# First normalisation kept in each block's own step, and an expert stage that only subtracts the mean before its matrix product

## The chip, the cores and the metric

The kernel runs on one core of one Trainium2 chip. The metric is the device time of one execution in microseconds (us); before the change it is 215.67 us, the median of 3 runs (215.56 to 215.81). Five engines work side by side on one core and meet only at semaphores: TensorE (PE in the rows; PEld is its weight load), VectorE (DVE), ScalarE (ACT), GpSimd (POOL) and SyncE (SP), which here only issues transfers.

## The reference

Two layers on x of 64 sequences x 64 positions x 256 channels, in fp32. The first is a WKV recurrence over the positions whose keys are the layer-normalised x and whose values are a second input; the second sends every token to the best of 8 experts.

```python
def _layernorm(x, axis=-1, eps=1e-05):
    m = jnp.mean(x, axis=axis, keepdims=True)
    v = jnp.var(x, axis=axis, keepdims=True)
    return (x - m) / jnp.sqrt(v + eps)
...
            def step(carry, kv_t):            # _wkv, per sequence and channel
                p, q, o = carry
                kt, vt = kv_t
                no = jnp.maximum(o, u + kt)
                A = jnp.exp(o - no)
                E = jnp.exp(u + kt - no)
                y = (A * p + E * vt) / (A * q + E)
...
        logits = jnp.einsum('th,eh->te', x, router_w)          # expert layer, x already normalised
        top_vals, top_idx = jax.lax.top_k(logits, TOP_K)
        top_w = jax.nn.softmax(top_vals, axis=-1)
        expert = top_idx[:, 0]
        weight = top_w[:, 0]
        gate = jnp.einsum('th,eih->eti', x, gate_w)
        up = jnp.einsum('th,eih->eti', x, up_w)
        act = jax.nn.silu(gate) * up
        out_e = jnp.einsum('eti,ehi->eth', act, down_w)
...
    x = x + _L0_xattn_ref(64, 64, 256, L0_xattn_w, L0_xattn_u, _layernorm(x, axis=-1), ctx_2048)
    x = x + _L0_ffn_ref(_layernorm(x, axis=-1), L0_ffn_router_w, L0_ffn_gate_w, L0_ffn_up_w, L0_ffn_down_w)
```

## The kernel before

The 4096 tokens pass through three stages.

**First stage, 0 to about 86 us.** Eight blocks of 512 tokens. Every engine has a function `step(t, s)`, called for s = 0, 1, 2, ..., and does in step s one part of each of several blocks: block s is normalised and turned to channels, block s-1 goes through the two scans, block s-2 is divided, block s-3 gets its router logits and is turned back to rows, block s-4 is stored. The order within an engine is the order of the calls in its `step`. One block's path is: VectorE takes mean and variance (`stats1`, lines 901 and 905); ScalarE makes 1/sqrt(var+eps) from a logarithm and an exponential (`ln1`, `get_rstd1`); VectorE makes the shift (`shift1`, tile nmr, line 912); ScalarE normalises three of four sub-blocks and GpSimd the last (`normalise` line 560, `normalise_last` line 432); TensorE transposes (`to_channels`, line 729); ScalarE takes exp(k) (`exp_k`, line 506) and exp(k+u) (`exp_ku`, line 511); VectorE scans exp(k) (sk) and GpSimd's product exp(k)*v (sv), both line 921; GpSimd adds the denominator (line 422), ScalarE inverts it by Ln and Exp (519, 525), TensorE adds up the numerator (`read_out`, 717 and 718), VectorE multiplies the two (`divide`, tile yt, line 931), and GpSimd adds x (`residual`, line 412; for the last two blocks VectorE does half of it, `add_half`, line 942).

The normalisation (statistics, rstd, shift, xn) of blocks 0 to 3 stands in the block's own step. From AHEAD = 3 on it stands one step earlier: step 3 takes its own block and then block 4 as well, step 4 takes block 5, and so on, so that step 7 has no normalisation. `first_best` picks each token's best expert in five short VectorE instructions that each wait for the one before (965 to 970); it runs for 16 columns of tokens inside step 7 between the two halves of `divide`, for 8 columns after `add_half(LATE)`, and twice for 4 columns at the end (LATE is block 6, FINAL is block 7).

**Second stage, to about 99 us.** VectorE and TensorE turn the choices into a table: 39 tiles of 128 rows, each tile of one expert. GpSimd waits for the table.

**Third stage, the expert tiles.** GpSimd gathers tile n's rows by an indirect transfer (line 467). VectorE takes the mean and variance (`moments` 1091, `join` 1098), then `normalise3` writes ng = (x - mean)*rstd (1141) and z = (second best logit's difference)*rstd (1144). TensorE transposes ng (783), ScalarE copies it out of PSUM (623), TensorE multiplies by the expert's gate and up weights (807), ScalarE takes SiLU of the gate half (630) and the tanh of z/2 (632), VectorE multiplies SiLU by the up half (`hidden`, tile hh, 1152), TensorE transposes (818), ScalarE copies (646), TensorE multiplies by the down weights (827), VectorE weighs and adds x (`finish`, tile ob, 1167), GpSimd scatters (473). TensorE's step n is: transpose tile n+2, gate and up of tile n+1, transpose hidden of tile n, down of tile n-1.

rstd of tiles 0, 1 and 2 is made by ScalarE (`first_rstd`, a Ln and an Exp each, after which the SiLU table is loaded, line 660). All others come from VectorE alone: one chain of 11 short instructions (`with_eps`, `root_seed`, and three turns of `root_square`, `root_times`, `root_better`, lines 1105 to 1128) for a group of tiles; the groups are tile 3, tiles 4 and 5, tiles 6 and 7, and then fours. VectorE's order for the first tiles is written out by hand (lines 1229 to 1293); from tile 7 on `step3(n)` repeats.

## Time and profile before

| | us |
|---|---|
| median of 3 runs | 215.67 |
| the profiled execution | 215.06 |
| its span | 213.0 |
| busy: PE, DVE, POOL, ACT | 171.2, 170.3, 139.1, 109.4 |
| first gather issued | 98.59 |
| gather of tile 0 landed, statistics start | 101.59 |
| last PE work ends | 208.4 |

The profiled execution is 0.6 us below the median, and its span leaves out 2.06 us around it. The shares of busy time say little here, since the three stages have different limits: VectorE has most of the first, TensorE all of the third from about 128 us on, where its busy time is the whole of the stretch.

### The profile page before, as it was taken

The numbers are of one execution on the slowest core, as the hardware profiler recorded it, in microseconds if no ns is written. First come the engines' busy times: TensorE is split into PE (matmuls) and PEld (weight loads), VectorE is DVE, ScalarE is ACT, GpSimd is POOL, SyncE is SP. The second block draws the span as 40 slices with busy tenths as digits, with TensorE's granted clock in tenths as the row PEclk, the third lists the DMA queues.
The fourth block names the chain that finished last, engine by engine and source line by source line (L and its number), as shares of the span: only waits on it lengthen the run. The fifth ranks groups of instructions, "written<-read, shape, count | busy, mean of one in ns | idle before, by whom it ended". The sixth has DMA issues, their size and how long they took to land.

```text
span 213.0 us, 3791 instructions
## 1 busy us (share of the span) xinstructions
PE 171.2 (80%) x824; PEld 120.5 (57%) x825; DVE 170.3 (80%) x618; ACT 109.4 (51%) x296; POOL 139.1 (65%) x141
## 2 busy tenths in 40 slices
PE   0329689499986989622499889999999999999991
PEld 0224366358645467521256557777777777777770
DVE  2999998899999886794689899987978786867431
ACT  3578794998997643420353323444344344434430
POOL 1196994998997972004777777777777777443335
PEclk9999999669999699655569999999999999999999
DMA  6678446876839979591344333323333244211110
GB/s 179 190 267 294 139 158 202 251 240 206 298 92 334 280 203 269 157 283 34 102 108 113 110 102 100 100 86 103 98 102 101 80 98 119 77 38 49 51 41 0
DMA packets 20731, 31.16 MB, mean 146 GB/s; under 512 B 2558, under 2 KB 14342, under 8 KB 20712
## 3 DMA queue, kind: packets, MB, share of 16 engines
q1 hardware_dynamic: 16520, 21.24, 31.7%
q0 software_dynamic: 3744, 9.47, 15.6%
q10 hardware_dynamic: 448, 0.23, 0.4%
q8 instruction: 7, 0.11, 0.2%
q14 instruction: 12, 0.10, 0.2%
HBM read 22.41 MB, written 9.44 MB: 150 GB/s over the span
## 4 chain that ended last, share of the span: by engine, by line
PE 52%; DVE 31%; issue 7%; ACT 5%; DMA 3%; POOL 1%; SPq 1%; DVEq 0%; ACTq 0%; POOLq 0%
PE bank L807 18%; PE bank L827 14%; DVE sv L921 5%; PE bank L717 4%; PE bank L718 4%; PE bank L818 3%; DVE six L901 3%; PE bank L783 3%; DVE sk L921 3%; PE bank L687 2%; DVE six L1091 2%; DVE ng L1141 2%; DMA shared<-x 1%; DMA shared<-x_rows,get_id 1%; ACT shared L560 1%
## 5 line engine op out<-in xcount | busy, mean ns | idle before, releaser
L467 POOL DMA_INDIRECT shared<-x_rows,get_id x39 | 37.8, 969 | 27.3 <-DVE get_id L1071 15.7
L807 PE MATMUL bank<-wgu,ngt 128*128 x156 | 55.4, 479 | 0.0
L473 POOL DMA_INDIRECT out<-ob,put_id x39 | 39.3, 1008 | 24.0 <-DVE ob L1167 16.4
L827 PE MATMUL bank<-wdn,hht 88*128 x156 | 40.1, 380 | 0.0
L807 PEld LDWEIGHTS bank<-wgu,ngt 128*128 128x128 f32 x156 | 27.6, 197 | 9.8 <-issue 1.9
L630 ACT ACTIVATE sg<-bank 128x176 f32<-128x176 f32 x39 | 12.4, 317 | 33.1 <-PE bank L807 33.0
L827 PEld LDWEIGHTS bank<-wdn,hht 88*128 88x128 f32 x156 | 26.5, 190 | 2.3
L623 ACT ACTIVATE ngt<-bank 128x256 f32<-128x256 f32 x39 | 15.0, 384 | 24.8 <-PE bank L783 24.1
L1152 DVE TENSOR_TENSOR hh<-bank,sg 128x176 f32<-128x176 f32 x39 | 13.2, 339 | 17.1 <-ACT sg L630 17.0
L729 PE MATMUL bank<-kc,shared 128*128 128x128 f32 x64 | 11.6, 333 | 17.9 <-ACT shared L560 15.5
L783 PE MATMUL bank<-kc,ng 128*128 128x128 f32 x78 | 16.0, 287 | 9.1 <-DVE ng L1141 9.0
L400 POOL TENSOR_TENSOR ev<-shared 128x512 f32<-128x512 f32 x16 | 20.0, 1273 | 3.4 <-ACT shared L506 3.4
L717 PE MATMUL bank<-ev,diag 128*128 128x512 f32 x32 | 19.2, 687 | 3.2 <-DVE sv L921 2.9
L412 POOL TENSOR_TENSOR x2t<-yt,shared 128x512 f32<-128x512 f32 x14 | 17.7, 1278 | 6.1 <-DVE yt L931 5.9
L729 PEld LDWEIGHTS bank<-kc,shared 128*128 128x128 f32 x64 | 9.0, 171 | 19.8 <-issue 10.7
L1167 DVE SCALAR_TENSOR_TENSOR ob<-bank,wt,shared 128x256 f32<-128x256 f32 x39 | 18.5, 475 | 2.0 <-PE bank L827 2.0
L422 POOL TENSOR_TENSOR eb<-eb,sk 128x504 f32<-128x504 f32 x16 | 19.8, 1261 | 0.0
L921 DVE TENSOR_TENSOR_SCAN sk<-bank,shared 128x512 f32<-128x512 f32 x16 | 18.7, 1201 | 0.8 <-ACT shared L506 0.8
L783 PEld LDWEIGHTS bank<-kc,ng 128*128 128x128 f32 x78 | 11.0, 147 | 14.7 <-DVE ng L1141 10.8
L1141 DVE TENSOR_SCALAR ng<-shared,mv,rstd 128x256 f32<-128x256 f32 x39 | 17.5, 448 | 2.0 <-ACT rstd L640 1.2
L921 DVE TENSOR_TENSOR_SCAN sv<-bank,ev 128x512 f32<-128x512 f32 x16 | 18.6, 1203 | 0.0
L1091 DVE BATCH_NORM_STATS2 six<-shared 128x6 f32<-128x256 f32 x39 | 16.2, 416 | 2.3 <-DMA shared<-x_rows,get_id 2.3
(103 smaller groups left out, 311.2 us busy)
## 6 DMA issues: line engine op xcount, KB each, us to landing
x_rows<-row SPq DMA_DIRECT2D x8, 528.0 KB, 5.5
shared<-ctx_t SPq DMA_DIRECT2D x8, 512.0 KB, 5.5
shared<-x_t SPq DMA_DIRECT2D x8, 512.0 KB, 4.4
shared<-x SPq DMA_DIRECT2D x7, 512.0 KB, 3.6
wgu<-gate_up_t SPq DMA_DIRECT2D x8, 352.0 KB, 5.9
wdn<-down_t SPq DMA_DIRECT2D x8, 176.0 KB
shared<-x_rows,get_id POOLq DMA_INDIRECT x39, 2.8
out<-ob,put_id POOLq DMA_INDIRECT x39, 2.5
```

The costliest lines, as they stand in the source:

```text
L400: nc.gpsimd.tensor_tensor(ev[h][:, g, :], ek[h][:, g, :], vt[h][:, g, :], ALU.mult).then_inc(ev_ready[h], 1)
L422: nc.gpsimd.tensor_tensor(now, now, by_seq(sk[h][:, g, :])[:, :, 0:T - 1], ALU.add)\
L467: pool.indirect_dma_start(out=xg[:, n, :], out_offset=None, in_=scratch, in_offset=bass.IndirectOffsetOnAxis(ap=get_id[:, n:n + 1], axis=0 ...
L473: pool.indirect_dma_start(out=out, out_offset=bass.IndirectOffsetOnAxis(ap=put_id[:, n:n + 1], axis=0), in_=ob[n % 4][:, :], in_offset=Non ...
L717: nc.tensor.matmul(num_ps[g][:, :], diag[:, g, :], ev[h][:, g, :], start=True, stop=False)
L729: last = nc.tensor.transpose(kt_ps[g][:, j * P:(j + 1) * P], xn[h][:, j, g * P:(g + 1) * P], ident)
L783: last = nc.tensor.transpose(ngt_ps[k % 2][:, g * P:(g + 1) * P], ng[k][:, g * P:(g + 1) * P], ident)
L807: last = nc.tensor.matmul(gu_ps[k % 2][:, 0:2 * I], ngt[k][:, g, :], wgu_flat[:, g, bass.ds(at, 2 * I)], start=(g == 0), stop=(g == G - 1))
L827: last = nc.tensor.matmul(o_ps[k % 2][:, 0:C], hht[k][:, a, :], wdn_flat[:, a, bass.ds(at, C)], start=(a == 0), stop=(a == 1))
L921: vec.tensor_tensor_scan(state[h][:, g, :], decay_ps[g][:, :], data[h][:, g, :], 0.0, ALU.mult, ALU.add).then_inc(done[h], 1)
L1091: vec.bn_stats(six3[:, at, :], xg[:, n, 0:C]).then_inc(six3_ready, 1)
L1141: vec.tensor_scalar(ng[k][:, :], xt_[:, 0:C], mv3[:, at, 0:1], rstd3[:, at:at + 1], ALU.subtract, ALU.mult).then_inc(ng_ready[k], 1)
```

## The change

First stage: the constant AHEAD and all that hangs on it go away. Every block's statistics, rstd, shift and xn stand in its own step, on VectorE, ScalarE and GpSimd; ScalarE normalises before it copies the first rows out, as it did before only in steps 1 to 3. `first_best` no longer runs in step 7; what it did there joins the next call, which now takes 24 columns. Third stage: `centre` writes ng = x - mean, which needs no rstd; z moves into a function of its own, `lead_of`, one tile nearer to its use; SiLU takes rstd as its scale, and `hidden` multiplies by rstd as well. ScalarE's `first_rstd` is gone, its table load stands right after the table stage, and the groups of the Newton chain are tiles 0 and 1, tiles 2 and 3, and then fours. Of VectorE's written-out order of the first tiles only a few lines are shown.

```diff
             def step(t, s):                      # ScalarE
-                if s <= AHEAD:
-                    coming = t
-                else:
-                    coming = next2(t) if active(s, -1) else None
+                coming = t if active(s, 0) else None
...
-                if coming and s <= AHEAD:
+                if coming:
                     normalise(coming)
                 if active(s, 3):
                     evacuate(before3, 0)
-                if coming and s > AHEAD:
-                    normalise(coming)
-                if s == AHEAD:
-                    ln1(next2(t))
-                    get_rstd1(next2(t))
-                    normalise(next2(t))
...
+            nc.scalar.preload_act_table(ACT.Silu)
...
-            def silu(t):
+            def silu(t, at):
                 i, k = t
+                wait(act, z_ready[k], i + 1)
                 wait(act, gu_ready[k], i + 1)
                 wait(act, hh_ready[k], i)
-                nc.scalar.activation(sg[k][:, :], gu_ps[k % 2][:, 0:I], ACT.Silu).then_inc(sg_ready[k], 1)
-                wait(act, z_ready[k], i + 1)
+                nc.scalar.activation(sg[k][:, :], gu_ps[k % 2][:, 0:I], ACT.Silu, scale=rstd3[:, at:at + 1])\
+                    .then_inc(sg_ready[k], 1)
                 nc.scalar.activation(th[k][:, :], z[k][:, :], ACT.Tanh, scale=0.5).then_inc(th_ready[k], 1)
...
             def step(t, s):                      # VectorE
                 before = back(t, 1, 2)
-                if s == AHEAD + 1:
-                    keep_logits(back(t, 4, 2))
-                    shift1(t)
-                if s <= AHEAD:
+                if active(s, 0):
                     stats1(t)
-                elif active(s, -1):
-                    stats1(next2(t))
-                if active(s, 4) and s > AHEAD + 1:
+                if active(s, 4):
                     keep_logits(back(t, 4, 2))
...
-                    divide(back(t, 2, 2), (0,))
-                    if s == BLOCKS - 1:
-                        dve.wait_ge(logit_read[0], 2)
-                        dve.wait_ge(logit_read[1], 2)
-                        first_best(0, 4 * JT)
-                    divide(back(t, 2, 2), (1,))
+                    divide(back(t, 2, 2))
                 scan(before, sv, ev, ev_ready, sv_ready)
-                if s == AHEAD:
-                    stats1(next2(t))
...
-            first_best(4 * JT, NT - 2 * JT)
+            first_best(0, NT - 2 * JT)
...
-            def normalise3(n):
+            def centre(n):
+
                 i, k = n // 4, n % 4
...
+                dve.wait_ge(mv3_ready, n + 1)
                 wait(dve, ngt_tr[k], i)
-                xt_ = xg[:, n, :]
-                vec.tensor_scalar(ng[k][:, :], xt_[:, 0:C], mv3[:, at, 0:1], rstd3[:, at:at + 1],
-                                  ALU.subtract, ALU.mult).then_inc(ng_ready[k], 1)
+                vec.tensor_scalar_sub(ng[k][:, :], xg[:, n, 0:C], mv3[:, n % SLOTS, 0:1]).then_inc(ng_ready[k], 1)
+
+            def lead_of(n):
+
+                i, k, at = n // 4, n % 4, n % SLOTS
+                dve.wait_ge(root_step, ROOT_STEPS * (group_of(n) + 1))
                 wait(dve, th_ready[k], i)
...
-                vec.tensor_tensor(hh[k][:, :], gu_ps[k % 2][:, I:2 * I], sg[k][:, :], ALU.mult).then_inc(hh_ready[k], 1)
+                vec.scalar_tensor_tensor(out=hh[k][:, :], in0=gu_ps[k % 2][:, I:2 * I], scalar=rstd3[:, at:at + 1],
+                                         in1=sg[k][:, :], op0=ALU.mult, op1=ALU.mult).then_inc(hh_ready[k], 1)
...
+            look(0)
+            centre(0)
+            look(1)
+            centre(1)
+            first_turn(0, 2)
```

VectorE, steps 3 and 4 of the first stage, before the change: from the sv scan of step 3 to that of step 4 (the digit behind a name is the buffer; six11, mv11 and nmr11 belong to an odd block, six10 to an even one).

```order
L921 SCALAR_TENSOR_TENSOR sv0<-bank6,ev0 128x512
L901 BN_STATS six10<-shared 128x6 x4
L905 BN_AGGR mv10<-six10 128x2 x4
L949 COPY logit<-bank7 128x32
L912 SCALAR_TENSOR_TENSOR nmr10<-mv10,rstd10 128x4
L901 BN_STATS six11<-shared 128x6 x4
L905 BN_AGGR mv11<-six11 128x2 x4
L921 SCALAR_TENSOR_TENSOR sk1<-bank3,shared 128x512
L912 SCALAR_TENSOR_TENSOR nmr11<-mv11,rstd11 128x4
L931 TENSOR_TENSOR yt0<-bank4,eb0 128x8x63
L921 SCALAR_TENSOR_TENSOR sv1<-bank3,ev1 128x512
```

The same place after the change.

```order
L895 SCALAR_TENSOR_TENSOR sv0<-bank6,ev0 128x512
L875 BN_STATS six10<-shared 128x6 x4
L879 BN_AGGR mv10<-six10 128x2 x4
L923 COPY logit<-bank7 128x32
L895 SCALAR_TENSOR_TENSOR sk1<-bank3,shared 128x512
L886 SCALAR_TENSOR_TENSOR nmr10<-mv10,rstd10 128x4
L905 TENSOR_TENSOR yt0<-bank4,eb0 128x8x63
L895 SCALAR_TENSOR_TENSOR sv1<-bank3,ev1 128x512
```

The second set of statistics (six11, block 5) and the shift ahead of it have left this step; block 4's shift now stands behind the sk scan of block 3, as it does in every later step.

VectorE, the first expert tiles, before the change (from tile 2's statistics to tile 0's hidden product).

```order
L1091 BN_STATS six3<-shared 128x6
L1098 BN_AGGR mv3<-six3 128x2
L1141 TENSOR_SCALAR ng2<-shared,mv3,rstd3 128x256
L1144 TENSOR_SCALAR z2<-shared,rstd3 128x1
L1105 TENSOR_SCALAR var3<-mv3 128x1
L1111 TENSOR_SCALAR rstd3<-var3 128x1
L1117 SCALAR_TENSOR_TENSOR root3<-rstd3 128x1
L1152 TENSOR_TENSOR hh0<-bank2,sg0 128x176
```

The same stretch after the change, from tile 1's centring on.

```order
L1096 TENSOR_SCALAR ng1<-shared,mv3 128x256
L1065 TENSOR_SCALAR var3<-mv3 128x2
L1071 TENSOR_SCALAR rstd3<-var3 128x2
L1096 TENSOR_SCALAR ng2<-shared,mv3 128x256
L1096 TENSOR_SCALAR ng3<-shared,mv3 128x256
L1103 TENSOR_SCALAR z0<-shared,rstd3 128x1
L1103 TENSOR_SCALAR z1<-shared,rstd3 128x1
L1065 TENSOR_SCALAR var3<-mv3 128x2
L1111 SCALAR_TENSOR_TENSOR hh0<-bank2,rstd3,sg0 128x176
```

All of ng0 to ng3 now stand ahead of z0, and a whole Newton chain for two tiles, with the first turn of the next, stands ahead of the first hidden product.

## Rows read from the trace of the kernel before

**Rows 1.** Windows: busy us of each engine in one step of the first stage and two stretches of the third, granted clock, DMA.

```profile
core 0: us, PE busy (x) PEld busy (x) DVE busy (x) ACT busy (x) POOL busy (x), PEclk, DMA share, GB/s
46.76:54.63 7.87, 7.87 (x44) 5.39 (x43) 7.77 (x23) 6.97 (x16) 6.90 (x7) 1.00 0.69 227
101.60:128.20 26.60, 22.14 (x83) 13.79 (x84) 23.23 (x110) 10.47 (x36) 20.20 (x22) 0.83 0.40 107
128.20:208.40 80.20, 80.15 (x387) 59.42 (x385) 60.21 (x286) 33.51 (x127) 52.23 (x53) 1.00 0.28 82
```

**Rows 2.** Timeline of VectorE, step 5: start, us, line, [idle before].

```profile
42.36 2.33 DVE L921 TENSOR_TENSOR_SCAN sv<-bank,ev 128x512 f32<-128x512 f32 x2
44.60 1.38 DVE L901 BATCH_NORM_STATS2 six<-shared 128x6 f32<-128x256 f32 x4
...
46.76 2.32 DVE L921 TENSOR_TENSOR_SCAN sk<-bank,shared 128x512 f32<-128x512 f32 x2
48.99 0.14 DVE L912 SCALAR_TENSOR_TENSOR nmr<-mv,rstd 128x4 f32<-128x4 f32 x1
...
50.23 2.33 DVE L921 TENSOR_TENSOR_SCAN sv<-bank,ev 128x512 f32<-128x512 f32 x2
```

**Rows 3.** Timeline of VectorE, step 4.

```profile
34.64 0.16 DVE L912 SCALAR_TENSOR_TENSOR nmr<-mv,rstd 128x4 f32<-128x4 f32 x1 [0.23 <-ACT rstd L552]
...
37.48 2.34 DVE L921 TENSOR_TENSOR_SCAN sk<-bank,shared 128x512 f32<-128x512 f32 x2 [0.76 <-ACT shared L506]
...
41.76 0.68 DVE L931 TENSOR_TENSOR yt<-bank,eb 128x504 f32<-128x504 f32 x1 [0.73 <-ACT eb L525]
```

**Rows 4.** Timeline of VectorE, steps 7 and 8.

```profile
64.31 0.28 DVE L965 TENSOR_REDUCE best<-logit 128x16 f32<-128x128 f32 x1
64.62 1.29 DVE L966 TENSOR_TENSOR is_best<-logit,best 128x128 f32<-128x128 f32 x1
...
67.76 0.68 DVE L931 TENSOR_TENSOR yt<-bank,eb 128x504 f32<-128x504 f32 x1
...
75.09 0.68 DVE L931 TENSOR_TENSOR yt<-bank,eb 128x504 f32<-128x504 f32 x1 [1.02 <-PE bank L718]
```

**Rows 5.** Timeline of VectorE, end of the first stage.

```profile
79.15 0.23 DVE L966 TENSOR_TENSOR is_best<-logit,best 128x64 f32<-128x64 f32 x1
...
80.75 0.68 DVE L931 TENSOR_TENSOR yt<-bank,eb 128x504 f32<-128x504 f32 x1 [0.59 <-ACT eb L525]
...
82.07 0.68 DVE L931 TENSOR_TENSOR yt<-bank,eb 128x504 f32<-128x504 f32 x1 [0.64 <-PE bank L718]
```

**Rows 6.** Timeline of ScalarE: two normalisations in a row.

```profile
51.25 1.57 ACT L560 ACTIVATE shared<-shared,nmr,rstd 128x256 f32<-128x256 f32 x3
...
58.60 1.59 ACT L560 ACTIVATE shared<-shared,nmr,rstd 128x256 f32<-128x256 f32 x3
```

**Rows 7.** Timeline of GpSimd: two denominators in a row.

```profile
52.63 2.48 POOL L422 TENSOR_TENSOR eb<-eb,sk 128x504 f32<-128x504 f32 x2
...
60.83 2.47 POOL L422 TENSOR_TENSOR eb<-eb,sk 128x504 f32<-128x504 f32 x2
```

**Rows 8.** Timeline of TensorE: three numerators, then the hidden transpose of expert step 6.

```profile
51.90 1.02 PE L717 MATMUL bank<-ev,diag 128*128 128x512 f32 x2
...
59.97 1.13 PE L717 MATMUL bank<-ev,diag 128*128 128x512 f32 x2 [0.54 <-DVE sv L921]
...
69.62 2.03 PE L717 MATMUL bank<-ev,diag 128*128 128x512 f32 x2 [2.40 <-DVE sv L921]
...
128.17 0.38 PE L818 MATMUL bank<-kc,hh 128*88 128x128 f32 x2
```

**Rows 9.** Timeline of VectorE, tile 0 of the expert stage.

```profile
102.83 0.41 DVE L1141 TENSOR_SCALAR ng<-shared,mv,rstd 128x256 f32<-128x256 f32 x1 [0.60 <-ACT rstd L640]
```

**Rows 10.** Lines of VectorE from 99 us on: count, busy us, mean ns, idle before.

```profile
L1152 DVE TENSOR_TENSOR hh<-bank,sg 128x176 f32<-128x176 f32 x39 | 13.2, 339 | 17.1 <-ACT sg L630 17.0
...
L1122 DVE TENSOR_TENSOR root<-root,var 128x4 f32<-128x4 f32 x21 | 3.3, 157 | 0.1
```

More of the change, by code:

```diff
@@ L1187, in step3 @@
             def step3(n):
-                new = n + 9 if n + 9 < TILES else None
-                g = (n + 5) // 4
-                rooted = n >= 7 and 4 * g < TILES
+                new = n + 8 if n + 8 < TILES else None
+                g = (n + 3) // 4
                 a, b = 4 * g, min(4 * g + 4, TILES)
                 c = ROOT_STEPS * (g + 1)
-                first, second = rooted and n % 4 == 3, rooted and n % 4 == 0
+                first, second = a < TILES and n % 4 == 1, a < TILES and n % 4 == 2
                 if n + 3 < TILES:
-                    normalise3(n + 3)
+                    centre(n + 3)
                 if first:
@@ L1227, in step3 @@
                     root_square(a, b, c + 5)
-            for n in range(ACT_TILES - 1):
-                look(n)
-                normalise3(n)
+                if n + 2 < TILES:
+                    lead_of(n + 2)
+            look(0)
[3 more added lines that the diff above has]
+            first_turn(0, 2)
             look(2)
+            centre(2)
+            turn(0, 2, 1)
             look(3)
-            normalise3(2)
-            first_turn(3, 4)
-            look(4)
@@ L1251, in _ @@
+            turn(2, 4, 2)
+            lead_of(2)
+            lead_of(3)
+            look(4)
+            hidden(1)
+            weight(1)
+            look(5)
+            centre(4)
             look(6)
-            look(7)
             hidden(2)
             weight(2)
-            normalise3(5)
+            look(7)
+            centre(5)
             finish(0)
-            first_turn(6, 8)
+            first_turn(4, 8)
             hidden(3)
-            turn(6, 8, 1)
+            turn(4, 8, 1)
@@ L1261, in _ @@
             weight(3)
-            turn(6, 8, 2)
+            turn(4, 8, 2)
+            lead_of(4)
             look(8)
+            centre(6)
+            finish(1)
             look(9)
-            normalise3(6)
-            finish(1)
-            look(10)
             hidden(4)
             weight(4)
+            lead_of(5)
+            look(10)
+            centre(7)
+            finish(2)
             look(11)
-            normalise3(7)
-            finish(2)
-            first_turn(8, 12)
@@ L1276, in _ @@
             hidden(5)
-            turn(8, 12, 1)
             weight(5)
-            turn(8, 12, 2)
+            lead_of(6)
             look(12)
-            normalise3(8)
-            finish(3)
-            look(13)
-            hidden(6)
-            weight(6)
-            normalise3(9)
-            finish(4)
-            look(14)
-            hidden(7)
-            weight(7)
-            look(15)
-            for n in range(7, TILES):
+            for n in range(5, TILES):
                 step3(n)
```

73 lines of the change are left out of this document (22 added, 51 removed).

## The prediction

> **What bounds the kernel now.** I read the windows first, by stage, then the timeline of VectorE where it is full, then those of the engines it waits for. From 128 us to the end TensorE is busy 80.15 of 80.20 us at the full clock [rows 1]: nothing that VectorE or ScalarE save there shortens the run. From the first expert tile to that point, 26.6 us, VectorE is busy for 23.23 and TensorE for 22.14 [rows 1]; this is a run-up, in which VectorE hands over normalised tiles more slowly than TensorE could take them. In the first stage look at a single step: from one sk scan to the next, 7.87 us, VectorE works 7.77 and TensorE all of it, ScalarE 6.97, GpSimd 6.90 [rows 1]. VectorE's order in that step has no idle bracket from 42.36 to 50.23 [rows 2]. So the first stage is VectorE's there, the others close behind. Its idle time lies elsewhere: three waits in step 4 [rows 3], one in step 8 [rows 4], two at the end [rows 5].
>
> **First stage: what the change moves.** In step 4 VectorE now takes statistics of two blocks' worth of normalisation before it scans, and waits 0.23 us for ScalarE's rstd, 0.76 for exp(k) and 0.73 for the inverse [rows 3]. exp(k) of block 3 is late there because ScalarE first makes the whole normalisation of block 4, rstd and shift included. In the change step 4 is an ordinary step: no second block, exp(k) of block 3 right after its transposes. The three waits go: -1.72 us. The 1.78 us of statistics themselves (44.60 to 46.38 in step 5) only move from step 4 to step 7, so they cost nothing in the sum.
>
> In step 7 the best-expert chain stands between the two halves of the division, from 64.31 to 67.76: 3.45 us [rows 4], all on VectorE, which has no idle time there. It goes from this place: -3.45 us. Its comparisons take long there: 1.29 us for 128 elements [rows 4], against 0.23 us for 64 elements at 79.15 [rows 5].
> The Trainium skill, page "SBUF — State Buffer", section "Who interferes with whom", says that a VectorE instruction with two inputs in SBUF shares a port with a GpSimd instruction that reads SBUF, and that whoever comes second waits for the whole of the other; both rows agree with it, since GpSimd adds all through step 7 and rests at 79.15. By this rule the change has a price of its own: had GpSimd been adding beside the 24-column chain, its two comparisons would cost about 1 us more each, and the first stage would gain about 2 us less.
>
> Step 8: the 1.02 us wait for the numerator [rows 4] comes from TensorE, which idled 2.40 us for the late sv scan and then ran the first pair in 2.03 us instead of 1.02 [rows 8], which is the 1.2 GHz level instead of 2.4. With the chain out of step 7 that idle stretch has no cause. -1.02 us.
>
> Against this stands the end of the stage. The chain behind the add of block 6 grows from 8 to 24 columns. No row shows 24 columns; from below it costs nothing (the waits of 0.59 and 0.64 us behind it [rows 5] swallow it), from above its two comparisons at 1.29 us plus one wait for a GpSimd instruction of the same length, 3.2 us more than now. I take 0.7 us for the longer chain, from the 0.23 us row at 64 elements, rather than the crowded one, since GpSimd has by then only half adds left; and since block 6's sum and the chain may each meet one of those, I set the two waits (1.23 us) as gone and one GpSimd instruction (1.3 us) as met: +0.75 us together.
>
> Does a block's normalisation fit into its own step? From the shift nmr to that block's exp(k) lie ScalarE's normalisation (1.57 us [rows 6]), TensorE's eight transposes and a first exponential: 1.5 us, an estimate from the 1.02 us of a numerator pair [rows 8] and half as much for ScalarE; 3.1 us together. VectorE needs exp(k) at the next step's sk scan, after the division (1.24 us from 48.99 to 50.23), the sv scan (2.24) and statistics with logits (2.16) [rows 2]: 5.64 us. Slack 2.5 us, up to 2 where ScalarE is still at exp(k+u). ScalarE then waits for the transposes between normalising and exp(k): today it goes round in 7.35 us (51.25 to 58.60 [rows 6]) without that wait; with it, about 1 us less the row copy that now stands in it (0.5), some 7.9. GpSimd goes round in 8.20 us already (52.63 to 60.83 [rows 7]) with the same instructions as before, and TensorE in 8.07, of which 0.54 is a wait [rows 8]. VectorE's sum is 7.87. So the step stays at about 8.1 us; from below a step could gain 0.3, from above lose 0.5, in four steps -1.2 to +2 us; I take 0.
>
> First stage: -1.72 - 3.45 - 1.02 + 0.75 = -5.4 us. Weights, rows and table shift with it, since each of SyncE's issues waits for a step; no transfer ends the stage today.
>
> **Expert stage.** ng no longer needs rstd. For tile 0 and again for tile 1 VectorE idles 0.60 us for ScalarE's logarithm and exponential ([rows 9], one of two alike): -1.2 us. Up to tile 7 there are now four Newton chains (tile 3, 4 and 5, 6 and 7, 8 to 11), each of 11 instructions that wait for one another; by the hidden product of tile 6 the change has made three (0 and 1, 2 and 3, 4 to 7) and begun the fourth. One chain less: 11 x 0.157 us [rows 10] = 1.73 us. The rest is the same work in another order: statistics, 9 centred tiles, 4 finished tiles. -2.9 us by the hidden transpose of tile 6, which stands at 128.17 [rows 8] and from where TensorE is full. From above the gain is TensorE's idle time in this run-up, 26.6 - 22.14 = 4.5 us [rows 1]; from below nothing (second rival).
>
> Three edits I set at 0. `hidden` gets a scalar: between 0 and 0.14 us each, the whole of a short instruction of that kind [rows 2], hidden in the full stretch under VectorE's 20 us of idle time [rows 1]; without that cover 39 x 0.14 = 5.5 us. `centre` loses one scalar: between 0 and the same 0.14 us, with the other sign; the two cancel in the run-up. SiLU with a scale from memory lengthens a ScalarE that works 33.5 of 80.2 us [rows 1]; VectorE waits for it 17 us in all [rows 10], and TensorE has a down product and a transpose to do meanwhile.
> In ng's row 256 elements take 0.41 us [rows 9]. The Trainium skill, page "VectorE: DVE Perf Modes", section "Mode 2×_2P — use both read ports for one tensor", says that an fp32 instruction with one tensor in SBUF and its output there makes two elements per cycle; the row, 1.6 ns per element with everything in it, is too long for that, so I hold `centre` to ng's time. By the rule each centring would be about 0.13 us shorter, and the run-up would gain about 1.2 us more.
>
> **Sum.** -5.4 - 2.9 = -8.3 us on the profiled execution: 215.06 - 8.3 = 206.8; the runs' median lies 0.6 above that execution, so 207.4.
>
> **Rivals.** First: the chain within the step is too long after all, and VectorE waits for exp(k) in steps 4 to 8. It takes 5.4 / 4 = 1.35 us per step beyond the slack of 2 to eat the whole gain: 215.67 - 2.9 = 212.8. For it: ScalarE, GpSimd and TensorE are all within 1 us of the step, so each delay is passed on. Against it: steps 1 to 3 already run in this order, and steps 2 and 3 show no such bracket.
> Second: the expert stage gains nothing, since SiLU now waits for z, and z for a whole chain. The first hidden product then comes no sooner: tiles 0 and 1 centred, 11 chain steps (1.73 us) with tiles 2 and 3 between them, and two z before SiLU. 215.67 - 5.4 = 210.3. For it: the new order puts ng3 ahead of z0. Against it: by my count SiLU of tile 0 starts within 0.2 us of today, while the later tiles come sooner.
> Third, slower: TensorE, in its fixed order, waits in every step for xn of the same step, and its clock falls. It would stand idle about 1 us per step at that place; today a wait of 2.40 us was followed by pairs at 2.03 us [rows 8]. If half its work in steps 4 to 8 ran at 1.2 GHz, about 7.5 us a step (8.07 less the waits) would become 11.2, 3.1 above the step: 5 x 3.1 = 15.5, less 8.3, so 222.9. It decides from 1.7 us per step on. Against it: the 0.54 us wait [rows 8] left the clock at 1.00 in that step.
> Fourth: neither half does what it says, for both reasons together: 215.7.
>
> **Chances.** The forecast 0.60; first rival 0.14; second 0.13; third 0.09; fourth 0.04. A measurement of this kernel can't tell less than 0.2% (0.4 us) from no change. Faster: 0.60 + 0.14 + 0.13 = 0.87; same 0.03; slower 0.10 (the third, and part of the fourth). The range: the forecast with its bounds reaches from 204.6 (1.2 us from the steps, 1.6 from the run-up) up to the first rival, and I end it at 212.0, inside that rival, leaving out the slower cases and about half of the first.
>
> **What would show it.** Right: the sv scans of steps 4 to 7 about 8.1 us apart without a bracket; the best-expert chain once, near 74 us, with short comparisons; the first gather near 93 us instead of 98.59; the hidden transpose of tile 6 some 23.7 us after the first statistics instead of 26.6; 2.5 us per tile from there. Wrong: brackets before the sk scans, released by ScalarE's exp(k) (first rival); the first hidden product more than 7.2 us behind the first statistics and later ones no sooner (second); a granted clock below 1.00 between 40 and 66 us (third).

## The result, and the profile after

The changed kernel takes 209.25 us (median of 4 runs, 207.62 to 210.29) where the kernel before takes 215.74 on the same chip: a ratio of 0.967, 95% interval 0.958 to 0.976. In the last experiment, the same kernel once more, the ratio is 0.965 (0.960 to 0.971). The prediction was 207.4 us, with a range of 204.6 to 212.0. The profiled execution takes 208.79 us, 6.27 less than that of before; its line numbers are lower than those of before, by 47 at the end. Medians are of all runs; ratios and the spreads given below leave out single runs more than 1.5% above the fastest of their kernel.

By stage, in the two profiled executions:

| | before | after | change, us |
|---|---|---|---|
| start to sv scan of step 3 | 29.93 | 31.20 | +1.27 |
| that scan to the sv scan of step 8 (five steps) | 45.76 | 40.83 | -4.93 |
| from there to the table scan | 12.32 | 12.36 | +0.04 |
| table scan to the first expert statistics | 13.58 | 13.62 | +0.04 |
| to the hidden transpose of tile 6 | 26.58 | 23.91 | -2.67 |
| all the rest | 86.89 | 86.87 | -0.02 |

Windows of the changed kernel, as [rows 1]: one step of the first stage (sk scan to sk scan), the run-up of the expert stage, and what follows it.

```profile
core 0: us, PE busy (x) PEld busy (x) DVE busy (x) ACT busy (x) POOL busy (x), PEclk, DMA share, GB/s
52.28:60.14 7.86, 7.22 (x42) 5.00 (x41) 7.76 (x22) 7.63 (x19) 7.50 (x7) 1.00 0.89 297
98.00:121.90 23.90, 20.03 (x82) 13.11 (x83) 21.78 (x102) 8.41 (x29) 18.11 (x20) 0.90 0.40 109
121.90:202.10 80.20, 80.20 (x387) 59.41 (x385) 60.74 (x292) 36.32 (x127) 54.11 (x55) 1.00 0.28 86
```

The last stretch has kept its length, 80.20 us, with TensorE busy for all of it. The run-up is shorter by 2.7 us; VectorE is still the fullest engine in it. What stands close behind TensorE in the last stretch, experiment 9 shows.

Timeline of VectorE in step 4, where [rows 3] had three waits. None is left.

```profile
35.60 2.32 DVE L895 TENSOR_TENSOR_SCAN sk<-bank,shared 128x512 f32<-128x512 f32 x2
37.83 0.30 DVE L886 SCALAR_TENSOR_TENSOR nmr<-mv,rstd 128x4 f32<-128x4 f32 x1
38.06 1.26 DVE L905 TENSOR_TENSOR yt<-bank,eb 128x504 f32<-128x504 f32 x2
39.24 2.32 DVE L895 TENSOR_TENSOR_SCAN sv<-bank,ev 128x512 f32<-128x512 f32 x2
```

The same in step 5 (first row), step 8 (two rows) and at the stage's end, against [rows 4, 5]. The comparison of 192 elements takes 0.36 us; but step 8 now has two waits for a numerator, 1.86 us together, where it had one of 1.02.

```profile
47.28 0.68 DVE L905 TENSOR_TENSOR yt<-bank,eb 128x504 f32<-128x504 f32 x1 [0.37 <-PE bank L692]
...
69.78 0.68 DVE L905 TENSOR_TENSOR yt<-bank,eb 128x504 f32<-128x504 f32 x1 [0.90 <-PE bank L692]
71.42 0.68 DVE L905 TENSOR_TENSOR yt<-bank,eb 128x504 f32<-128x504 f32 x1 [0.96 <-PE bank L692]
...
75.62 0.36 DVE L940 TENSOR_TENSOR is_best<-logit,best 128x192 f32<-128x192 f32 x1
...
78.46 0.68 DVE L905 TENSOR_TENSOR yt<-bank,eb 128x504 f32<-128x504 f32 x1 [0.64 <-PE bank L692]
```

Timeline of TensorE, against [rows 8]: transposes of xn and the next numerator in VectorE's steps 5 and 8, then the hidden transposes of tiles 0 and 6.

```profile
40.63 1.43 PE L703 MATMUL bank<-kc,shared 128*128 128x128 f32 x8 [0.91 <-ACT shared L552]
...
42.71 1.91 PE L691 MATMUL bank<-ev,diag 128*128 128x512 f32 x2
...
64.77 1.67 PE L703 MATMUL bank<-kc,shared 128*128 128x128 f32 x8 [0.60 <-ACT shared L552]
...
67.09 1.75 PE L691 MATMUL bank<-ev,diag 128*128 128x512 f32 x2
...
106.04 0.42 PE L792 MATMUL bank<-kc,hh 128*88 128x128 f32 x2 [1.52 <-DVE hh L1111]
...
121.92 0.38 PE L792 MATMUL bank<-kc,hh 128*88 128x128 f32 x2
```

TensorE waits for xn of the same step, and behind two of these waits its pairs take 1.91 and 1.75 us instead of 1.02, near the 1.2 GHz level. This is the third rival, in small. Windows of TensorE alone (busy, granted clock, DMA share, GB/s) show it, between stretches at full clock.

```profile
40.00:50.00 10.00, 9.37 (x47) 0.83 0.63 213
50.00:60.00 10.00, 9.36 (x51) 1.00 0.90 286
60.00:70.00 10.00, 9.39 (x43) 0.83 1.00 327
```

Timeline of GpSimd: the denominators of steps 6, 7 and 8. Its round is still 8.18 us ([rows 7]: 8.20), and 4.90 from step 7 to the shorter step 8.

```profile
57.88 2.47 POOL L418 TENSOR_TENSOR eb<-eb,sk 128x504 f32<-128x504 f32 x2
...
66.06 2.47 POOL L418 TENSOR_TENSOR eb<-eb,sk 128x504 f32<-128x504 f32 x2
...
70.96 2.47 POOL L418 TENSOR_TENSOR eb<-eb,sk 128x504 f32<-128x504 f32 x2
```

Timeline of ScalarE: two normalisations in a row, 8.30 us apart ([rows 6]: 7.35), each still 1.6 us.

```profile
38.99 1.59 ACT L552 ACTIVATE shared<-shared,nmr,rstd 128x256 f32<-128x256 f32 x3
...
47.29 1.57 ACT L552 ACTIVATE shared<-shared,nmr,rstd 128x256 f32<-128x256 f32 x3
```

Timeline of VectorE, first tiles, against [rows 9]: tile 0 is centred without the 0.60 us wait, tile 1's statistics wait 0.24 for their gather, z comes at 104.24.

```profile
98.69 0.35 DVE L1096 TENSOR_SCALAR ng<-shared,mv 128x256 f32<-128x256 f32 x1
99.28 0.43 DVE L1051 BATCH_NORM_STATS2 six<-shared 128x6 f32<-128x256 f32 x1 [0.24 <-DMA shared<-x_rows,get_id]
...
104.24 0.46 DVE L1103 TENSOR_SCALAR z<-shared,rstd 128x1 f32<-128x1 f32 x2
```

Lines of VectorE from 98 us on (count, busy us, mean ns, idle before), against [rows 10], and under it the line of ScalarE's SiLU.

```profile
L1111 DVE SCALAR_TENSOR_TENSOR hh<-bank,rstd,sg 128x176 f32<-128x176 f32 x39 | 15.5, 397 | 15.6 <-ACT sg L616 15.5
```

```profile
L616 ACT ACTIVATE sg<-bank,rstd 128x176 f32<-128x176 f32 x39 | 15.9, 407 | 36.2 <-PE bank L781 30.6 <-DVE z L1103 4.1 <-issue 1.5
```

### The profile page after: what moved, and what is told of

It reads as the page before. It is cut to its first block, busy times and chain, and to the rows that moved or that the text cites. A ratio compares the mean times of both kernels' runs of the same rounds, so it can differ in the third digit from the quotient of the medians.

```text
span 206.7 us, 3815 instructions
## 1 busy us (share of the span) xinstructions
PE 169.2 (82%) x824; PEld 120.7 (58%) x825; DVE 165.9 (80%) x613; ACT 111.5 (54%) x290; POOL 139.0 (67%) x141
## 4 chain that ended last, share of the span: by engine, by line
PE 57%; DVE 26%; issue 7%; ACT 3%; DMA 3%; POOL 1%; SPq 1%; DVEq 0%; ACTq 0%; POOLq 0%
PE bank L781 20%; PE bank L801 14%; PE bank L691 5%; DVE sv L895 4%; PE bank L757 4%; PE bank L692 4%; PE bank L792 4%; DVE sk L895 4%; DVE six L875 3%; PE bank L661 3%; PE bank L703 2%; ACT shared L552 2%; DMA shared<-x 2%; DVE six L1051 1%; PE bank L681 1%
## 5 line engine op out<-in xcount | busy, mean ns | idle before, releaser
L781 PE MATMUL bank<-wgu,ngt 128*128 x156 | 53.9, 469 | 0.0
L616 ACT ACTIVATE sg<-bank,rstd 128x176 f32<-128x176 f32 x39 | 15.9, 407 | 36.2 <-PE bank L781 30.6
L781 PEld LDWEIGHTS bank<-wgu,ngt 128*128 128x128 f32 x156 | 27.1, 193 | 9.2 <-issue 0.7
L1111 DVE SCALAR_TENSOR_TENSOR hh<-bank,rstd,sg 128x176 f32<-128x176 f32 x39 | 15.5, 397 | 15.6 <-ACT sg L616 15.5
L661 PEld LDWEIGHTS bank<-rwt,x2t 128*128 128x128 f32 x128 | 15.5, 192 | 3.3 <-issue 3.3
```

What stands on the lines that cost most here:

```text
L661: last = nc.tensor.matmul(logits_of(t)[:, j, :], x2t[h][:, g, j * P:(j + 1) * P], rwt[:, g, :], start=(g == 0), stop=(g == G - 1))
L781: last = nc.tensor.matmul(gu_ps[k % 2][:, 0:2 * I], ngt[k][:, g, :], wgu_flat[:, g, bass.ds(at, 2 * I)], start=(g == 0), stop=(g == G - 1))
```

## The experiments

Times are medians; ratios are to the kernel before on the same chip, with 95% intervals. "Steps" are the distances of the sv scans from step 3 to step 8, "tail" is from the last of them to the table scan, "run-up" from the first expert statistics to the hidden transpose of tile 6, all read from VectorE's and TensorE's timelines.

| | us | ratio | steps 4 to 8 | sum | tail | run-up |
|---|---|---|---|---|---|---|
| before | | | 12.43 7.87 8.48 9.65 7.33 | 45.76 | 12.32 | 26.58 |
| after | 209.25 | 0.967 (0.958 to 0.976) | 8.04 8.64 7.87 8.19 8.09 | 40.83 | 12.36 | 23.91 |
| 1 first stage only | 211.86 | 0.979 (0.974 to 0.984) | 8.05 8.63 7.87 8.21 8.11 | 40.87 | 13.97 | 26.64 |
| 2 expert stage only | 214.02 | 0.990 (0.984 to 0.996) | 12.42 7.87 8.47 9.66 7.33 | 45.75 | 12.30 | 24.26 |
| 3 chain late only | 214.24 | 0.989 (0.985 to 0.993) | 12.39 7.87 8.48 7.38 7.37 | 43.49 | 12.83 | 26.71 |
| 4 chain put back | 209.80 | 0.969 (0.964 to 0.974) | 8.51 7.87 8.20 10.74 6.64 | 41.96 | 12.84 | 24.09 |
| 5 extra transposes | 209.55 | 0.963 (0.958 to 0.969) | 8.20 8.19 8.20 8.20 7.37 | 40.16 | 13.23 | 23.97 |
| 6 z first | 209.32 | 0.965 (0.960 to 0.970) | 8.18 8.59 7.86 8.50 7.65 | 40.78 | 13.35 | 23.98 |
| 7 no rstd operands | 208.40 | 0.959 (0.954 to 0.964) | 8.04 8.65 7.87 8.56 7.64 | 40.76 | 12.13 | 23.49 |
| 8 more transposes | 210.05 | 0.964 (0.959 to 0.970) | 8.59 7.87 8.21 8.22 7.37 | 40.26 | 14.39 | 23.94 |
| 9 two turns | 208.52 | 0.964 (0.958 to 0.969) | 8.12 8.74 7.87 8.50 7.64 | 40.87 | 12.25 | 21.82 |
| 10 and another order | 208.11 | 0.961 (0.956 to 0.966) | 8.05 8.63 7.87 8.20 8.08 | 40.83 | 12.37 | 23.63 |
| 11 and extra transposes | 207.55 | 0.958 (0.953 to 0.963) | 8.21 8.20 8.20 8.19 8.19 | 40.99 | 13.97 | 22.51 |
| 12 after again | 208.73 | 0.965 (0.960 to 0.971) | 8.05 8.71 7.87 8.49 7.65 | 40.77 | 12.16 | 23.33 |

**1 and 2: each half alone.** The edit is the first-stage half of the diff, or the other half.

> Only the first stage is changed; the expert stage is that of the kernel before. Theory A (the sum of the prediction: two parts that add up, the first stage worth 5.4 us): 215.7 - 5.4 = 210.3 us. Theory B (the first stage gave less than forecast, because TensorE now waits for xn in its own step and its clock falls there, as at 42.71 and 67.09 us after the change; what was saved beyond that came from the expert stage): 212 us or more. Under both the run-up from the first statistics to the hidden transpose of tile 6 stays at 26.6 us, since its code is that of before.

> Only the expert stage is changed; the first stage is that of the kernel before. Theory A: 215.7 - 2.9 = 212.8 us, with 23.7 us from the first statistics to the hidden transpose of tile 6 (the trace after the change has 23.91 against 26.58). Theory B (second rival: SiLU waits for z, the gain of the run-up needs something else than the shorter chain): above 214 us. The first gather stays near 98.6 us under both.

The ratios are worth 4.6 us and 2.2 us (0.0212 and 0.0103 of 216), together 6.8; the whole change is worth 7.2 to 7.5. So the halves add up within their intervals. Both come out below the forecast (5.4 and 2.9), each with the forecast still inside its interval; the medians lie nearer to theory B's 212 for number 1 and at the border of the two theories for number 2. The first half's profile has the five steps of the changed kernel to 0.04 us, but a tail 1.6 us longer: TensorE's wait of 0.75 us is followed by slow pairs there, while in the changed kernel's own profile the same wait, 0.75 us at 74.31, leaves the next pair at 1.02. Timeline of TensorE, experiment 1:

```profile
73.81 0.66 PE L693 MATMUL bank<-kc,x2t 128*128 128x128 f32 x4 [0.75 <-ACT row L494]
74.30 1.59 PE L703 MATMUL bank<-ev,diag 128*128 128x512 f32 x2
```

**3 and 4: the best-expert chain.** Number 3 is the kernel before with this edit, number 4 the changed kernel with the reverse of it.

```diff
-                    divide(back(t, 2, 2), (0,))
-                    if s == BLOCKS - 1:
...
-                        first_best(0, 4 * JT)
-                    divide(back(t, 2, 2), (1,))
+                    divide(back(t, 2, 2))
...
-            first_best(4 * JT, NT - 2 * JT)
+            first_best(0, NT - 2 * JT)
```

> The kernel before, with the best-expert chain alone moved out of step 7 (24 columns behind the add of block 6); the normalisation stays one block ahead. Theory A: the chain is worth -3.45, the numerator wait of step 8 -1.02, the longer chain +0.75: 215.7 - 3.7 = 212.0 us, and step 4 keeps its three waits (0.23, 0.76, 0.73). Theory B (the chain is all of the gain of the first stage, and the normalisation in its own step gains nothing or costs): 215.7 - 5 = 210.5 us, as much as the whole first-stage part.

> The changed kernel, with the best-expert chain of 16 columns put back into step 7 between the two halves of the division. Theory A: 209.2 + 3.7 = 212.9 us at most; less if the two waits of step 8 that the changed kernel shows (0.90 and 0.96 us) now lie under the chain, since TensorE finishes meanwhile: 209.2 + 3.45 - 1.9 = 210.8 us. Theory B (the chain is all of the gain): 214 us.

Moved out alone, the chain takes 2.27 us from the steps (45.76 to 43.49) and adds 0.51 to the tail: 1.76 us, by the ratio 2.4. That is with the old order around it. With the normalisation in its own step, moving it out takes 1.13 from the steps (41.96 to 40.83) and 0.48 from the tail; by the medians 0.55. The two tail figures can't be laid to the chain for certain: in both runs the half add at the start of the tail takes 1.28 and 1.25 us beside a GpSimd addition instead of 0.67, and the tail of the changed first stage alone lies between 12.13 and 13.97 us in seven profiles. Neither is the 3.7 of theory A, whose smaller figure for number 4, 210.8, comes nearest; theory B's 210.5 and 214 are 3.7 and 4.2 us off. The look-ahead was the larger part: without it the steps fall by 3.80 us with the chain in place (45.76 to 41.96) and by 2.66 without. Where the chain's gain goes, two rows of VectorE in experiment 3 show, in steps 7 and 8:

```profile
66.28 0.68 DVE L931 TENSOR_TENSOR yt<-bank,eb 128x504 f32<-128x504 f32 x1 [1.07 <-ACT eb L525]
...
73.65 0.68 DVE L931 TENSOR_TENSOR yt<-bank,eb 128x504 f32<-128x504 f32 x1 [1.08 <-ACT eb L525]
```

VectorE comes earlier and waits for ScalarE's inverse, which waits for GpSimd's denominator. GpSimd in experiment 4:

```profile
57.57 2.48 POOL L418 TENSOR_TENSOR eb<-eb,sk 128x504 f32<-128x504 f32 x2
...
66.34 1.26 POOL L408 TENSOR_TENSOR x2t<-yt,shared 128x512 f32<-128x512 f32 x1 [1.79 <-DVE yt L905]
67.56 2.48 POOL L418 TENSOR_TENSOR eb<-eb,sk 128x504 f32<-128x504 f32 x2
...
72.46 2.48 POOL L418 TENSOR_TENSOR eb<-eb,sk 128x504 f32<-128x504 f32 x2
```

GpSimd waits 1.79 us for the second half of the division, which stands behind the chain, and that round becomes 9.99 us long, 1.81 more than without the chain (8.18). The chain itself takes 2.55 us here (63.04 to 65.59) and not the 3.45 of before: one comparison takes 1.36 us beside a GpSimd addition, the other 0.29 while GpSimd waits. So some seven tenths of that time reach the next engine, and step 8 then has slack that gives some back (6.64).

**5 and 8: TensorE kept busy.** The edit of number 5, ahead of the wait for xn; number 8 adds the same at three places more.

```diff
             def to_channels(t):
...
+                if 2 * i + h >= 3:
+                    wait(pe, eb_ready[ph], 2 * pi + 1)
+                    keep_busy(6, kt_ps[0])
                 wait(pe, xn_ready[h], 2 * i + 2)
```

> The changed kernel, with six extra 128x128 transposes on TensorE (results not used) ahead of each wait for xn from step 3 on, and ahead of the wait for the row copy in step 8, so that TensorE does not stand idle there. Theory C (the waits that VectorE still has for numerators, 0.37 in step 5 and 0.90 and 0.96 in step 8, come from TensorE's clock, which fell after its waits of 0.91 and 0.60 us for xn): the numerator pairs of these steps stay at 1.02 us, the granted clock is 1.00 from 30 to 80 us, step 8 keeps only the wait for ScalarE's inverse (about 0.5 us), and the time falls by 1 to 1.5 us, to about 207.9; the runs lie closer together. Theory D (the place in the order is to blame, not the clock): six transposes are about 0.65 us of added work per step, so no gain, or up to 1 us slower.

> As e5, with further extra transposes in three more idle stretches of TensorE: ahead of the first and of the second block's transposes (14 and 16), and behind the table's matrix products while the first gather is under way (28). Theory C: beyond e5 the first numerator pair (2.08 us at 17.67) runs in 1.02 and VectorE's wait of 1.02 at 22.90 goes, -0.8 us; the first gate and up product of an expert tile (2.26 us) takes 1.4, but the first hidden product waits for z by then, so 0 to -0.5 us: about 206.8 in all. Theory D: no gain over e5, or slower where the added transposes are still running when xn or the first rows arrive.

In experiment 5 the granted clock is 1.00 in each window of 10 us from 30 to 80 us, the numerator pairs of steps 4 to 8 take 1.02, and step 8 keeps the wait for the inverse alone. So the clock did cause the numerator waits. Experiment 11, with the same extra transposes there, is the counter-test: its clock fell ahead of step 8 all the same (0.83 from 60 to 70 us), a numerator wait of 0.73 us came back, and step 8 took 8.19 us instead of 7.37. TensorE's transposes of the last xn, experiment 5 and then 11:

```profile
64.56 1.09 PE L711 MATMUL bank<-kc,shared 128*128 128x128 f32 x8 [0.43 <-ACT shared L552]
```

```profile
64.14 1.96 PE L711 MATMUL bank<-kc,shared 128*128 128x128 f32 x8 [0.43 <-ACT shared L552]
```

In experiment 5 the steps gain only 0.67 us in all, each but the last now as long as GpSimd's round, 8.20; and the tail loses 0.87. TensorE, ahead of its work, waits there for the last block's sum, and slow logits follow (1.85 us at full clock). VectorE and then TensorE, experiment 5:

```profile
70.50 0.68 DVE L916 TENSOR_TENSOR yt<-bank,eb 128x504 f32<-128x504 f32 x1 [1.07 <-ACT eb L517]
...
73.73 1.29 DVE L927 TENSOR_TENSOR x2t<-yt,shared 128x512 f32<-128x512 f32 x1
...
82.03 0.19 DVE L934 COPY logit<-bank 128x32 f32<-128x32 f32 x1 [1.08 <-PE bank L661]
```

```profile
79.49 2.44 PE L661 MATMUL bank<-rwt,x2t 128*128 128x8 f32 x16 [1.31 <-DVE x2t L927]
```

The second row is the half add that the prediction feared to meet a GpSimd instruction: 1.29 us here, where GpSimd adds from 73.19 to 74.47, and 0.67 in the changed kernel. The Trainium skill, "SBUF — State Buffer", "Who interferes with whom", has a VectorE instruction with two inputs in SBUF contend with a GpSimd instruction that reads SBUF; this row agrees. Experiment 8 removes the slow first numerators, but TensorE then waits 3.41 us for the next xn, and the slow ones stand there: the waits move. Neither is measurably faster (0.963 and 0.964 against 0.965; the changed kernel itself was not run on the chip of experiments 5 to 8), and their runs lie no closer (207.8 to 210.35, 207.5 to 210.5). Theory C is right on the cause and wrong on the worth; D's balance, no gain, is what was measured.

**6: z first.** Ahead of tile 2, the whole chain of tiles 0 and 1:

```diff
             first_turn(0, 2)
-            look(2)
-            centre(2)
             turn(0, 2, 1)
-            look(3)
-            centre(3)
             turn(0, 2, 2)
             lead_of(0)
             lead_of(1)
+            look(2)
+            centre(2)
+            hidden(0)
```

> The changed kernel, with another order of VectorE at the start of the expert stage: the Newton chain of tiles 0 and 1 and both z run without tiles 2 and 3 between their steps, so z0 comes about 2 us earlier (102.2 instead of 104.24). Theory A' (TensorE waits 1.52 us for the first hidden product because SiLU waits for z): the first hidden transpose comes 7 us behind the first statistics instead of 8.03, the one of tile 6 1 to 1.4 us sooner, time about 208.1. Theory B' (the run-up is by now TensorE's own work, or later hidden products are late all the more, since the chain runs without cover): tile 6 at 23.9 us as before, time unchanged within 0.3 us, or slower by up to 1 us.

The first hidden transpose comes at 7.57 us instead of 8.03, the one of tile 6 at 23.98: theory B'. TensorE waits later, for a centred tile that VectorE has not come to. Timeline of TensorE, experiment 6:

```profile
110.81 0.44 PE L757 MATMUL bank<-kc,ng 128*128 128x128 f32 x2 [1.22 <-DVE ng L1096]
```

**7: without the two operands.** SiLU has no scale and `hidden` is the plain product of before.

> The changed kernel without the multiplications by rstd in SiLU and in the hidden product (both left out of the computation). It tells what these operands cost: after the change SiLU takes 407 ns instead of 317, the hidden product 397 instead of 339. Theory A (set at 0, hidden under TensorE from tile 7 on; in the run-up a few tenths): 209.0 us, within 0.3 of the changed kernel; SiLU back near 317 ns. Rival: the two lie on the way from gate and up to the hidden transpose and TensorE waits for them at every tile of the run-up: 7 x 0.15 = 1 us faster; or at every tile: 39 x 0.15 = 5.8 us faster.

SiLU takes 318 ns again and the hidden product 336. The run-up, 23.49 us, lies inside the range of six profiles with the operands (23.33 to 24.26). Behind it the period of a tile stays at 2.49 us but for two of 2.89 and 2.66 us, for the reason that experiment 9 shows. The ratio, 0.959, is 1.4 us below that of experiment 12, on another chip and within the intervals; the rival's 5.8 us is excluded, its 1 us is not. Set at 0 was right as far as these profiles can tell.

**9, 10 and 11: shorter chains.** Number 9 leaves out the third Newton turn, as below; number 10 also changes the order (both z ahead of tile 3's statistics, hidden products earlier, weights and `finish` later); number 11 adds extra transposes.

```diff
-        ROOT_STEPS, ROOT_SEED = 11, 1597463007.0
+        ROOT_STEPS, ROOT_SEED = 8, 1597463007.0
...
-            turn(0, 2, 2)
-            turn(2, 4, 2)
-            turn(4, 8, 2)
```

> The changed kernel with two Newton turns in each chain instead of three (8 instructions instead of 11; rstd keeps a relative error of a few millionths). Theory A' (in the run-up VectorE is the bound, as its timeline without idle brackets from 101 to 122 us says): three chains up to the hidden product of tile 6 lose three instructions each at 0.195 us from start to start (100.23, 100.42, 100.63, 100.82 after the change): 9 x 0.195 = 1.75 us where nothing stands between, less where other work fills the gaps; hidden transpose of tile 6 at 22.2 to 23.0 us behind the first statistics instead of 23.91, time 207.5 to 208.4 beside 209.2. Theory B' (the run-up is TensorE's own work by now): 23.9 us as before, 209.2.

> As e9, and VectorE's order of the first expert tiles changed: z0 and z1 before tile 3's statistics, hidden products earlier, weights and finishes later. Theory A': the first hidden transpose at about 6.6 us behind the first statistics instead of 8.03, tile 6 at 21.5 to 22.5 us; 207.0 to 207.9. Theory B': first hidden transpose earlier, tile 6 no sooner than in e9, because what was put off (centred tiles, the chain of tiles 4 to 7) makes TensorE wait later, as in e6 (1.22 us for ng at 110.81).

> As e10, with the extra transposes of e8 and more: 18 ahead of the wait for xn in step 2, and 10 ahead of the logits of the last block, where e5 and e8 still lost time (VectorE waited 1.08 and 2.22 us for logits of the last block, which took 2.44 and 3.58 us instead of 1.85 after 1.31 and 1.35 us of idle). Theory C: granted clock 1.00 from 15 to 85 us; from the sv scan of step 3 to the table scan 52.4 us (changed kernel 53.19, the same code 54.84 and 54.13 in other runs); 1 us below e10, and runs closer together. Theory D: as in e5 what is saved in one step is waited for in the next (ScalarE's inverse 1.07 us): no difference from e10.

Nine short instructions fewer bring the run-up from 23.33 (experiment 12) or 23.91 to 21.82 us: VectorE was its bound, theory A'. In this shorter run-up TensorE's timeline shows no wait after the first two sets of weights, which are at the low clock; from there a tile takes its 2.49 us.

```profile
99.87 2.55 PE L781 MATMUL bank<-wgu,ngt 128*128 x4
...
102.64 2.27 PE L781 MATMUL bank<-wgu,ngt 128*128 x4
```

But the gain doesn't last: from the hidden transpose of tile 6 to the end the profiled execution takes 88.33 us instead of 86.87 (experiment 12 and the changed kernel), so 1.46 of the 1.51 to 2.09 us come back. GpSimd, `finish` on VectorE and the hidden transpose's weight load on TensorE in experiment 9 show where:

```profile
162.54 1.02 POOL L465 DMA_INDIRECT out<-ob,put_id  x1 [0.30 <-issue]
...
165.14 1.02 POOL L465 DMA_INDIRECT out<-ob,put_id  x1 [0.30 <-issue]
```

```profile
165.57 0.48 DVE L1127 SCALAR_TENSOR_TENSOR ob<-bank,wt,shared 128x256 f32<-128x256 f32 x1 [1.38 <-DMA out<-ob,put_id]
```

```profile
166.80 0.16 PEld L792 LDWEIGHTS bank<-kc,hh 128*88 128x88 f32 x2 [0.71 <-DVE hh L1111]
```

GpSimd issues one store and one gather per tile, 2.60 us together in both kernels, which is longer than TensorE's 2.49; and its first store comes 18.5 us after the first statistics here and 18.4 in the changed kernel. A TensorE that starts sooner runs up against that: between 150 and 195 us VectorE waits ten times, 8.6 us in all, until an earlier store has landed and its buffer is free, and in six tiles the hidden transpose then waits, 2.3 us in all. In the changed kernel four such waits, 2.4 us, stay on VectorE. This is read from the traces; no experiment made GpSimd's share shorter.

The order of experiment 10 loses most of the run-up's gain at once (23.63). Of the 1.8 us, 0.86 is one period of 3.35 us, where `finish` was put off and the down product waits for its buffer (first fence below); 0.52 is a wait for a centred tile. In experiment 11 the clock is 0.70 from 78 to 86 us although TensorE is busy all the time there (second fence, a window with all engines), and the logits of the last block take 2.65 us (third).

```profile
114.41 1.12 PE L801 MATMUL bank<-wdn,hht 88*128 x4 [0.60 <-DVE ob L1127]
```

```profile
78.00:86.00 8.00, 8.00 (x53) 7.57 (x53) 4.61 (x23) 1.20 (x2) 0.65 (x1) 0.70 0.42 131
```

```profile
80.40 2.65 PE L661 MATMUL bank<-rwt,x2t 128*128 128x8 f32 x16
```

By the ratios numbers 9, 10 and 11 lie 0.1, 0.4 and 0.7% below the changed kernel beside them, each within the intervals; number 11 is the lowest, clearly below the kernel before; that it beats the changed kernel is likely but not shown, since the intervals overlap. Number 11 pays part of its shorter run-up back as number 9 does (87.81 us from tile 6 to the end). Experiment 9's order with TensorE kept busy during the first gather was not tried.

**12: the changed kernel again.**

> The changed kernel once more, beside the three others on the same chip, so that they can be compared with it. All theories: a ratio of 0.965 to 0.970 to the kernel before. Theory C says its runs spread by 2 us again, and that from the sv scan of step 3 to the table scan it takes between 52.9 and 54.8 us, by how often the clock falls; theory D says that this stretch is 53.2 us within 0.3.

Its runs spread from 207.02 to 209.32 us, those of before on that chip from 215.28 to 217.96, so the spread is not the change's. The stretch from step 3 to the table scan takes 52.93 us here, and 53.19, 54.84, 54.13, 52.89, 53.12 and 53.20 in six other profiles of the same first stage. The 52.93 itself fits both theories; the other six cover theory C's range and not theory D's. But the five steps alone take 40.76 to 40.87 in all seven, although the slow pairs do not stand in the same steps (here at 42.21 and 58.05 instead of 42.71 and 67.09); what varies is the tail, 12.13 to 13.97. Timeline of TensorE, experiment 12:

```profile
56.13 1.28 PE L703 MATMUL bank<-kc,shared 128*128 128x128 f32 x8 [0.59 <-ACT shared L552]
...
58.05 1.91 PE L691 MATMUL bank<-ev,diag 128*128 128x512 f32 x2
```

## Why the prediction was right, and where its sizes were off

The forecast case came true: both halves give what they were meant to, and the time lies in its own range. It was 1.9 us too low. On the profiled execution 2.0 us are missing: 1.27 at the start, 0.55 in the first stage, 0.23 in the run-up. That the first stage comes so near is in part luck, since its errors cancel: of the five steps the chain was to take 4.47 (3.45 and the wait of step 8) and took 2.27 (experiment 3) or 1.13 (against experiment 4), and the normalisation in its own step was to take 1.72 and took 3.80 or 2.66. Point by point, from the profiles:

- Step 4. Forecast -1.72 for three waits and -1.78 for statistics that move to step 7, -3.50 together. Measured -4.39 (12.43 to 8.04): the waits went, and with the second block a second shift and short delays around it. Experiments 3 and 4 show that this was the larger part of the first stage's gain, not the chain.
- Steps 5 and 6, set at 0: +0.77 and -0.61. The slack of 2 to 2.5 us was enough: no row has VectorE waiting for exp(k) in steps 4 to 8 of the changed kernel (in experiment 12 one does, 0.23 us at 66.32). The 0.37 us in step 5 is a numerator behind a slow pair.
- Step 7. Forecast -3.45 + 1.78 = -1.67, measured -1.46 (9.65 to 8.19). Right in this sum.
- **Step 8, the step that failed.** Forecast -1.02: "With the chain out of step 7 that idle stretch has no cause." Measured +0.76 (7.33 to 8.09), 1.8 us off. The idle stretch for the sv scan went, but TensorE now waits 0.60 us for xn and its clock falls all the same. Experiment 5, at full clock, shows that a second wait stands behind this one: step 8 then takes 7.37, with 1.07 us for the inverse behind GpSimd's round. The step was counted on VectorE, where the next engine behind it should have been asked; [rows 7] had its 8.20 us, and the text said so without using it as a floor.
- The tail. Forecast +0.75, measured +0.04: the chain takes 1.90 us (75.24 to 77.14) where that of 8 columns took 1.25 (78.91 to 80.16), as forecast; one of the two waits went, and neither half add met GpSimd. In experiment 5 both do. With the same first stage this tail runs from 12.13 to 13.97 us, so that +0.04 is one draw, and the forecast's +0.75 lies inside what it can be.
- The start, +1.27, was in no term, and its code is unchanged: the first rows landed 0.56 us later, and a numerator wait of 0.25 became 1.02 behind TensorE's first pairs, slower here (2.08 and 1.62 us) than before (1.80 and 1.01). In twelve other profiles the scan of step 3 starts between 30.26 and 31.48, in kernels with either first stage; the profile of before, at 29.93, was the earliest of all, so the sum started from a favourable one.
- The run-up. Forecast -2.9, measured -2.67, -2.32 in experiment 2 and -3.25 in experiment 12. Of the two waits of 0.60, 0.24 came back as a wait for the second gather, which the rstd had hidden: -0.96. The remaining -1.71, found by subtraction, is close to the chain's 1.73, closer than profiles of the same code agree (23.33 to 24.26). Experiment 9 bears out the price of a chain's instruction in the run-up: nine fewer are worth 1.5 to 2.1 us there.
- The edits set at 0: experiment 7 shows nothing in the run-up beyond the spread of the same code.
- The full stretch. That TensorE fills it came true, but the reason why it stays full is narrower than the prediction had it: GpSimd's round of 2.60 us per tile is longer than TensorE's 2.49, and a run-up much shorter than this one makes TensorE wait (experiment 9).

The rivals. The first didn't happen. The second did by half: the first hidden product comes at 7.57 us behind the first statistics, past the 7.2 that was to mark it, and SiLU waits for z; but tile 1's transpose comes 0.4 us sooner and tile 6's 2.67. The third happened in small: the clock falls in two steps, worth 0.67 us of the steps by experiment 5, because GpSimd's round hides the rest. The fourth didn't happen.

## What to carry to other kernels

When an engine loses work, ask how long the next engine's round is before booking the whole of it: 3.45 us of VectorE were worth 2.3 of the steps in one order, and 2.55 us were worth 1.1 in the other, because GpSimd went round in 8.2. The same holds for a start that is made sooner: in experiment 9 nearly all of it was paid back, since GpSimd's stores came no sooner. Terms that share a cover don't add: price each alone and on top of the others, as experiments 3 and 4 do. And a profile is one draw; two of the same code differ by 2.0 us from step 3 to the table scan here (52.89 and 54.84), so a sum made against one carries that.

## What the runs showed of the hardware

TensorE fell to the low level after waits of 0.43 to 0.91 us between busy stretches (0.43 at 64.14 of experiment 11), but not after each such wait (0.81 us at 32.60 and 0.64 at 57.05 of the changed kernel left 1.09 and 1.10 us for the same eight transposes), and in experiment 11, from 78 us on, with no wait in the record. Which wait it will be differs between executions of one program.

A scale read from memory makes ScalarE's SiLU 90 ns longer (317 to 407 ns, 318 without it in experiment 7). The Trainium skill, "ScalarE: Activation LUTs", "What ACT_TABLE_LOAD costs", gives about 93 ns for each such operand; the runs agree. On VectorE the scalar of the hidden product costs 58 ns (339 to 397), and `centre`, with one scalar fewer than ng had, takes 372 ns instead of 448 on the mean.

A comparison of 128 elements on VectorE took 1.36 us beside a GpSimd addition and the next one, as large, 0.29 us while GpSimd stood still (63.34 and 64.74 of experiment 4).
